# Moving bias splits, a weight difference, the velocity beta and two softmax products from VectorE to GpSimd

## What was changed

GpSimd takes over from VectorE the difference of biases and of weights, the split of the bias rows, the addition of beta to the token rows, and the softmax product of the first two pairs. The high and middle parts of the biases are read as the upper halves of the f32 words, so that VectorE's and ScalarE's rounded copies go. The velocity rows take two operations with two inputs and a scalar instead of four, both ahead of the first pair's scores. VectorE takes the third pair's phases ahead of the second pair's statistics. The second pair's product and the third pair's `shift` change places in its list. ScalarE takes all sines and then the table of the exponential ahead of the first transposed copy. TensorE's filler matmuls ahead of the third transposition go from four to one. (Cut: the declarations of semaphores.)

```diff
@@ -126,8 +126,8 @@
 
         rw = sb("rw", [BIAS_ROWS, 3 * D + D + E])
         rest = sb("rest", [BIAS_ROWS, 3 * D + E])
-        part = sb("part", [BIAS_ROWS, 3 * D + E], BF16)
-        second = sb("second", [BIAS_ROWS, 3 * D + E], BF16)
+        bias_high = rw.bitcast(BF16).rearrange("p (n two) -> p n two", two=2)[:, D:, 1]
+        bias_mid = rest.bitcast(BF16).rearrange("p (n two) -> p n two", two=2)[:, :, 1]
         bias3 = sb("bias3", [BIAS_ROWS, 3 * D + E], BF16)
         b_zv, b_proj, b_gate = bias3[:, 0:2 * D], bias3[:, 2 * D:3 * D], bias3[:, 3 * D:]
         w1_sb = sb("w1_sb", [P, E, F + FC])
@@ -155,6 +155,7 @@
         rstd = sb("rstd", [P, TILES + 1, 1])
         rstd2 = sb("rstd2", [P, TILES, 1])
         vn = sb("vn", [P, D])
+        h_beta = sb("h_beta", [P, D])
 
         attention = sb("attention", [P, 6, TILES, D])
         x1, x1T, hx, zs, att, attT = (attention[:, i] for i in range(6))
...
@@ -404,6 +408,20 @@
                                     allow_small_or_imprecise_dtypes=True)
                 ins.then_inc(ties_set, 1)
 
+            pool.wait_ge(ties_set, 2)
+            pool.wait_ge(rw_in, 16)
+            row = rw[:, D:]
+            pool.tensor_tensor(rw[:, D:2 * D], rw[:, 0:D], rw[:, D:2 * D], ALU.subtract).then_inc(bias_row, 1)
+            pool.wait_ge(bias_row, 1)
+            pool.tensor_tensor(rest[:, :], row, bias_high, ALU.subtract).then_inc(bias_rest, 1)
+            pool.wait_ge(bias_rest, 1)
+            pool.tensor_tensor(bias3[2 * QUARTER:, :], rest[2 * QUARTER:, :], bias_mid[2 * QUARTER:, :],
+                               ALU.subtract).then_inc(bias_low, 1)
+            pool.wait_ge(bias_low, 1)
+            pool.wait_ge(w_in, 16)
+            pool.tensor_tensor(w[:, D:2 * D], w[:, 0:D], w[:, D:2 * D], ALU.subtract).then_inc(wz_done, 1)
+            pool.wait_ge(wz_done, 1)
+
             n_var = [0]
 
             def inverse_root(n, at, m, r):
@@ -426,11 +444,28 @@
             pair_root(PAIR_ORDER[0], mv, rstd)
             pair_root(PAIR_ORDER[1], mv, rstd)
             inverse_root(HALF, slice(TILES, TILES + 1), mv, rstd)
+            pool.wait_ge(scale_in, 16)
+            pool.wait_ge(h_added, 1)
+            t, n = NOTES_AND_VEL, HALF
+            pool.tensor_tensor(h_beta[0:n, :], h[0:n, t, :], vel_gb[0:n, 1, :], ALU.add).then_inc(beta_added, 1)
             pool.wait_ge(x1_done, 2)
             residual(0, PAIR_ORDER[0])
+            pair_root(PAIR_ORDER[2], mv, rstd)
+            pool.wait_ge(x1_done, 3)
             residual(1, PAIR_ORDER[1])
-            pair_root(PAIR_ORDER[2], mv, rstd)
             residual(2, PAIR_ORDER[2])
+
+            def share(i, g):
+
+                a = slice(2 * g, 2 * g + 2)
+                pool.wait_ge(pv_done, i + 1)
+                pool.wait_ge(zrec_done, i + 1)
+                pool.tensor_tensor(att[:, a, :].rearrange("p t (h d) -> p t h d", d=DH),
+                                   pv[:, a, :].rearrange("p t (h d) -> p t h d", d=DH),
+                                   zrec[:, a, :, :].broadcast_to([P, 2, H, DH]), ALU.mult).then_inc(att_done, 1)
+
+            share(0, PAIR_ORDER[0])
+            share(1, PAIR_ORDER[1])
             for g in PAIR_ORDER:
                 pair_root(g, mv2, rstd2)
 
@@ -503,12 +538,14 @@
 
             sines(0)
 
-            act.wait_ge(bias_part, 1)
-            act.activation(bias3[0:QUARTER, :], part[0:QUARTER, :], ACT.Copy)
+            act.wait_ge(bias_row, 1)
+            act.activation(bias3[0:QUARTER, :], bias_high[0:QUARTER, :], ACT.Copy).then_inc(bias_copied, 1)
+            sines(1)
             act.wait_ge(bias_rest, 1)
-            act.activation(second[2 * QUARTER:, :], rest[2 * QUARTER:, :], ACT.Copy).then_inc(bias_second, 1)
-            sines(1)
-            act.activation(bias3[QUARTER:2 * QUARTER, :], rest[QUARTER:2 * QUARTER, :], ACT.Copy).then_inc(bias_done, 1)
+            act.activation(bias3[QUARTER:2 * QUARTER, :], bias_mid[QUARTER:2 * QUARTER, :], ACT.Copy
+                           ).then_inc(bias_copied, 1)
+            sines(2)
+            act.activation(scratch[:, 2:3], zeros[0:1, 0:1], ACT.Exp)
 
             def x1T_copy(i, g):
                 act.wait_ge(x1T_ps, i + 1)
@@ -527,10 +564,7 @@
                 act.wait_ge(h2T_ps, i + 1)
                 act.activation(h2T[:, 2 * g:2 * g + 2, :], ps_turn[g], ACT.Copy).then_inc(h2T_done, 1)
 
-            x1T_copy(0, PAIR_ORDER[0])
-            sines(2)
-            act.activation(scratch[:, 2:3], zeros[0:1, 0:1], ACT.Exp)
-            for step, i in ((x1T_copy, 1), (exps, 0), (exps, 1), (x1T_copy, 2), (attT_copy, 0), (exps, 2),
+            for step, i in ((x1T_copy, 0), (x1T_copy, 1), (exps, 0), (exps, 1), (x1T_copy, 2), (attT_copy, 0), (exps, 2),
                             (attT_copy, 1), (attT_copy, 2), (h2T_copy, 0), (h2T_copy, 1), (h2T_copy, 2)):
                 step(i, PAIR_ORDER[i])
 
@@ -625,7 +659,8 @@
             pe.matmul(ps_vel, vel_hid, vel_w2, start=True, stop=True).then_inc(vel_out, 1)
             keep_warm(4)
             pe.wait_ge(consts_set, 1)
-            pe.wait_ge(bias_done, 2)
+            pe.wait_ge(bias_copied, 2)
+            pe.wait_ge(bias_low, 1)
 
             def x1_turn(i, g):
                 if i == 0:
@@ -650,7 +685,10 @@
 
             def att_turn(i, g):
                 keep_warm(1)
-                pe.wait_ge(att_done, i + 1)
+                if i < 2:
+                    pe.wait_ge(att_done, i + 1)
+                else:
+                    pe.wait_ge(last_att_done, 1)
                 for t in range(2):
                     mm = pe.transpose(ps_turn[g][:, t, :], att[:, 2 * g + t, :], ident)
                 mm.then_inc(attT_ps, 1)
@@ -682,7 +720,7 @@
                     mm.then_inc(gate_done, 1)
 
             def idle(i, g):
-                keep_warm((1, 4)[i])
+                keep_warm(1)
 
             def gate_weights(i, g):
 
@@ -917,10 +955,11 @@
                 a = slice(2 * g, 2 * g + 2)
                 dve.wait_ge(zsum_done, i + 1)
                 dve.reciprocal(zrec[:, a, :, :], zsum[:, a, :, :]).then_inc(zrec_done, 1)
-                dve.wait_ge(pv_done, i + 1)
-                dve.wait_ge(zrec_done, i + 1)
-                dve.tensor_tensor(heads(att[:, a, :]), heads(pv[:, a, :]), wide(zrec[:, a, :, :]),
-                                  ALU.mult).then_inc(att_done, 1)
+                if i == 2:
+                    dve.wait_ge(pv_done, i + 1)
+                    dve.wait_ge(zrec_done, i + 1)
+                    dve.tensor_tensor(heads(att[:, a, :]), heads(pv[:, a, :]), wide(zrec[:, a, :, :]),
+                                      ALU.mult).then_inc(last_att_done, 1)
 
             def stat2(i, g):
 
@@ -936,56 +975,45 @@
                 norm(h2, mv2, rstd2, x2, x2_done, g)
 
 
-            dve.wait_ge(rw_in, 16)
-            then(dve.tensor_tensor(rw[:, D:2 * D], rw[:, 0:D], rw[:, D:2 * D], ALU.subtract))
-            row = rw[:, D:]
-            dve.tensor_copy(part[:, :], row).then_inc(bias_part, 1)
             fraction(0)
-            dve.wait_ge(bias_part, 1)
-            dve.tensor_tensor(rest[:, :], row, part[:, :], ALU.subtract).then_inc(bias_rest, 1)
             fraction(1)
             dve.wait_ge(sines_done, 1)
             dve.wait_ge(emb_in, 16)
             stat1(0, PAIR_ORDER[0])
-            dve.wait_ge(bias_second, 1)
-            dve.tensor_tensor(bias3[2 * QUARTER:, :], rest[2 * QUARTER:, :], second[2 * QUARTER:, :],
-                              ALU.subtract).then_inc(bias_done, 1)
+            fraction(2)
             dve.wait_ge(sines_done, 2)
             stat1(1, PAIR_ORDER[1])
             norm1(0, PAIR_ORDER[0])
-            dve.wait_ge(w_in, 16)
-            dve.tensor_tensor(w[:, D:2 * D], w[:, 0:D], w[:, D:2 * D], ALU.subtract).then_inc(wz_done, 1)
-            fraction(2)
-
-            n = HALF
+
+            n, t = HALF, NOTES_AND_VEL
+            g = PAIR_ORDER[2]
             dve.wait_ge(vel_out, 1)
             then(dve.bn_stats(stats[0:n, TILES, :], ps_vel[0:n, :]))
             dve.bn_aggr(mv[0:n, TILES, :], stats[0:n, TILES, :]).then_inc(var_done, 1)
-
-            g = PAIR_ORDER[2]
             dve.wait_ge(sines_done, 3)
-            then(dve.tensor_tensor(h[:, 2 * g:2 * g + 2, 0:HALF], h[:, 2 * g:2 * g + 2, 0:HALF],
-                                   ps_phase[g][:, :, D:], ALU.add))
+            dve.tensor_tensor(h[:, 2 * g:2 * g + 2, 0:HALF], h[:, 2 * g:2 * g + 2, 0:HALF],
+                              ps_phase[g][:, :, D:], ALU.add).then_inc(h_added, 1)
+            dve.wait_ge(scale_in, 16)
+            dve.wait_ge(var_done, 3)
+            scaled = tick(dve.scalar_tensor_tensor(vn[0:n, :], ps_vel[0:n, :], mv[0:n, TILES, 0:1], vel_gb[0:n, 0, :],
+                                                   ALU.subtract, ALU.mult))
             norm1(1, PAIR_ORDER[1])
             root_ready()
-            then(dve.tensor_scalar(vn[0:n, :], ps_vel[0:n, :], mv[0:n, TILES, 0:1], rstd[0:n, TILES, :],
```

(25 more changed lines are left out.)

## The computation

```python
def tok_ref(tokens, ...):          # token number -> row of 128; five ranges of tokens
    ...
    out = where(cat, token_emb[safe_idx], 0); out = where(time, t_emb, out)
    out = where(note, p_emb, out); out = where(vel, v_emb, out); out = where(dur, d_emb, out)
    # t_emb, d_emb: [n * lin_w + lin_b, sin(n * w + b)]; p_emb: sines and cosines
    # v_emb: e = gelu(v * w1 + b1) @ w2.T + b2; g * (e - mean(e)) / sqrt(var(e) + 1e-5) + beta

def attn_ref(x, W_qkv, b_qkv, W_proj, b_proj):
    ...
    attn = softmax((q - k) * SCALE, axis=-1)     # over the 16 elements of a head, token by token
    out = attn * v
    ...
    return x + (out @ W_proj + b_proj)

def ffn_ref(x, Ws, bs, W1, b1, W2, b2):
    probs = softmax(xt @ Ws + bs); prob_max = max(probs); routes = argmax(probs)
    y = gelu(xt @ W1[e] + b1[e]) @ W2[e] + b2[e]  # of the expert e = routes
    return y * prob_max

h = tok_ref(x)                                     # x: 32 x 128 token numbers below 668
h = h + attn_ref(layernorm(h)); h = h + ffn_ref(layernorm(h))
```

## The kernel as it stood

| what | value |
|---|---|
| median of 3 runs | 86.87 us (86.06 to 96.22) |
| profiled execution, its own time | 85.66 us |
| span of the profile | 83.9 us |
| TensorE busy | 73.0 us, 87% |
| VectorE busy | 51.4 us, 61% |
| GpSimd busy | 47.4 us, 57% |
| ScalarE busy | 35.3 us, 42% |

### Profiler output for the unedited kernel

How to read it: one execution, slowest core, us unless ns; L and a number is a source line. 1 busy time by engine, 2 the same in 40 slices (tenths; PEclk the granted TensorE clock), 3 DMA queues, 4 the chain that set the end, 5 groups by cost and what they waited for, 6 DMA issues and landing times.

```text
span 83.9 us, 2130 instructions
## 1 busy us (share of the span) xinstructions
PE 73.0 (87%) x711; PEld 61.3 (73%) x711; DVE 51.4 (61%) x181; ACT 35.3 (42%) x101; POOL 47.4 (57%) x76
## 2 busy tenths in 40 slices
PE   4999997588899569699999999999999999999800
PEld 1394373254694328599999998999999999999700
DVE  1388969889999995942834777787899920000000
ACT  3985373113342741652565666666504120202110
POOL 7606482430088882877787878774000878778720
PEclk9999999999999999999999999999999999999999
DMA  1777899999400000011107000012110325363744
GB/s 34 147 263 264 328 426 441 423 414 399 169 8 0 0 0 1 32 46 54 42 6 195 1 4 8 0 32 63 32 37 10 125 70 185 129 218 73 279 144 169
DMA packets 5586, 11.05 MB, mean 132 GB/s; under 512 B 1448, under 2 KB 3692, under 8 KB 5192
## 3 DMA queue, kind: packets, MB, share of 16 engines
q1 hardware_dynamic: 3770, 8.39, 27.4%
q0 software_dynamic: 1008, 1.14, 5.6%
q10 hardware_dynamic: 798, 1.38, 4.4%
HBM read 8.07 MB, written 2.84 MB: 130 GB/s over the span
## 4 chain that ended last, share of the span: by engine, by line
PE 48%; DVE 20%; POOL 14%; issue 8%; ACT 2%; DMA 2%; POOLq 2%; DVEq 0%
PE ps L769 15%; POOL attention L478 13%; PE ps L778 12%; PE ps L612 6%; PE ps L743 5%; PE ps L647 3%; PE ps L621 3%; DVE stats L875 2%; DVE x L883 2%; DMA table_rows<-acc 2%; POOLq L102 1%; DVE wide_rows L930 1%; PE ps L635 1%; ACT act_hid L570 1%; DVE mv L878 1%
## 5 line engine op out<-in xcount | busy, mean ns | idle before, releaser
L478 POOL DMA_INDIRECT attention<-table_rows,tok_place x12 | 11.9, 991 | 10.7 <-DMA table_rows<-acc 7.4
L570 ACT ACTIVATE act_hid<-ps,w_now 128x128 f32<-128x128 f32 x44 | 12.6, 369 | 7.8 <-PE ps L769 7.8
L470 POOL DMA_INDIRECT tok_place<-row_places,tok x12 | 12.7, 1062 | 3.7 <-issue 3.7
L778 PE MATMUL ps<-w_sb,act_hid 128*128 (+1 forms) x104 | 13.8, 275 | 0.0
L769 PE MATMUL ps<-xT,w_now 128*128 x88 | 12.0, 279 | 0.9 <-ACT xT L563 0.7
L778 PEld LDWEIGHTS ps<-w_sb,act_hid 128*128 128x128 f32 x104 | 12.7, 192 | 0.0
L612 PE MATMUL ps<-zeros 128*128 128x512 bf16 x31 | 11.1, 468 | 1.2 <-DVE zeros L858 1.2
L769 PEld LDWEIGHTS ps<-xT,w_now 128*128 128x128 f32 x88 | 10.7, 192 | 1.3 <-issue 1.2
L797 PE MATMUL ps<-acc,pick 128*128 128x128 bf16 x100 | 9.9, 220 | 0.0
L797 PE MATMUL ps<-tab_rest,pick 128*128 128x128 bf16 x100 | 9.7, 218 | 0.0
L797 PE MATMUL ps<-tab_low,pick 128*128 128x128 bf16 x100 | 9.6, 218 | 0.0
(11 more groups left out here) (162 smaller groups left out, 134.9 us busy)
## 6 DMA issues: line engine op xcount, KB each, us to landing
w_sb<-w SPq DMA_DIRECT2D x1, 2064.0 KB, 12.7
w_sb<-w SPq DMA_DIRECT2D x1, 2048.0 KB, 17.1
mm_in<-x_mm SPq DMA_DIRECT2D x1, 1280.0 KB, 8.1
out<-attention ACTq DMA_DIRECT2D x5, 256.0 KB
b_sb<-b SPq DMA_DIRECT2D x1, 512.0 KB, 17.9
out<-attention SPq DMA_DIRECT2D x2, 256.0 KB
acc<-rows_by_expert SPq DMA_DIRECT2D x1, 390.0 KB, 3.3
table_rows<-acc SPq DMA_DIRECT2D x5, 64.0 KB
```

The lines of the kernel that those rows point to most:

```text
L470: pool.indirect_dma_start(out=tok_place[:, j:j + 1], out_offset=None, in_=row_places.ap()[:, :], in_offset=bass.IndirectOffsetOnAxis(ap=to ...
L478: pool.indirect_dma_start(out=got[:, j, :], out_offset=None, in_=table_rows.ap()[:, :], in_offset=bass.IndirectOffsetOnAxis(ap=tok_place[: ...
L570: act.activation(act_hid[:, b % 2, c, :], ps_hid[b % 2][:, c, :], ACT.Gelu, bias=w1_step[b][:, F + c:F + c + 1]).then_inc(gelu_done, 1)
L778: mm = pe.matmul(ps_y[b % 2], act_hid[:, b % 2, c, :], w2_sb[:, one(b, experts[b]), c, :], start=(c == 0), stop=(c == FC - 1))
```

## On the chip

Run time went down by 2.8%.

The changed kernel takes 84.63 us (median of 20 runs, 83.21 to 87.03) where the kernel before takes 86.03 us; the ratio is 0.9724, 95% interval 0.9675 to 0.9773, so about 0.0276 x 86 = 2.4 us. In some executions TensorE's granted clock falls in part of the span, and these are longer, so the ratio is taken from the runs within 1.5% of the fastest of their kernel. Only 4 of the 20 runs of the changed kernel lie at 83.2 to 83.4 us.

A forecast was written before the change was run, and what follows sets the result against it. To about 25 us the three pairs pass through VectorE in order, alternating with TensorE; the chain is TensorE's up to 12.4 us. Gains less give-back sum to 0.8 us on some 86.4 us: 85.7 us predicted, 84.7 to 86.8 us.

The forecast's parts named there:

- the velocity rows behind the first shift: VectorE, 13.28 to 15.01 us: velocity work behind the first pair's shift claimed to lie on the path; moving it gains 0.55 us.
- the second shift would then start at 14.45 us: VectorE, second pair's shift: claimed to start at about 14.45 us instead of 15.01 us, after scores ending at 14.40 us; 0.55 us gained.
- the prediction's case: VectorE, second pair's shift: claimed start at about 14.45 us, behind TensorE's second scores ending at 14.40 us.
- 85.7 us would come out: Whole kernel: forecast time after a gain of 0.8 us, 1%, on undisturbed runs of some 86.4 us.
- The base of the sum: Whole kernel before the change: undisturbed runs taken as some 86.4 us, from which the 0.8 us gain was counted.
- most of the 2 us taken from VectorE: VectorE up to 12.4 us: more than 2 us of work removed, mostly hidden already because the chain there is TensorE's.
- the third pair would no longer wait for its root: VectorE at 16.13 us: the third pair's root would be long ready, removing a wait of 0.24 us.
- the second product's leaving the list: VectorE at 20.02 us: the 0.42 us product leaves ahead of the third pair's sums, up to 0.3 us more gained.
- GpSimd's times: GpSimd: 0.70 us per 128x256 sum against VectorE's 0.42 us, first product ending near 18.2 us; 0.1 to 0.3 us given back.
- the third pair's phases: VectorE: two phases of 0.42 us claimed to cost the first normalised pair about 0.2 us, hidden behind filler matmuls.

## Looking back

### Why the prediction was right in direction and wrong in size

The main cause of the 2.8% (ratio 0.9724) is VectorE's list between the first shift (the operation that takes the largest value from a pair's scores, once TensorE has them) and the third pair's normalisation: in the undisturbed trace of the changed kernel (83.32 us) that normalisation starts at 14.09 us instead of 16.13 us, and everything behind moves by about the same 2 us. Two parts of the change make it: the velocity rows move ahead of the first shift, and the bias split and the weight difference leave VectorE, which gives them the room. With the velocity rows alone put back behind the first shift the kernel kept only 0.8% (ratio 0.9918), with the bias split and the weight difference alone put back on VectorE only 1.05% (0.9895), and with both put back, and the four filler matmuls so that the third pair's scores kept the upper clock, nothing (0.9994, 0.9953 to 1.0034). How the gain divides between the two is not shown, since the traces with one part put back ran scores at the lower level of TensorE's clock.

The clock decides how much of this an execution gets: the new list can use its room only if the second pair's scores end early. It is most of the reason why the size came out so far from the 1% forecast.

Point by point:

- That the velocity rows behind the first shift are what lies on the path: right. They and the third pair's statistics filled VectorE from 13.28 to 15.01 us before.
- That the second shift would then start at 14.45 us, right behind scores that end at 14.40 us: wrong, and this is the term of the sum that was mis-sized. It was 0.55 us in the prediction and 1.72 us in the undisturbed trace (15.01 to 13.29 us). The 14.40 us came from one trace, in which TensorE ran the first pair's scores at its lower level (1.96 us). In the kernel before, VectorE came to the second shift later than that end, so the end was not binding and nothing there showed that it can move. In the undisturbed trace of the changed kernel the first scores took 1.12 us and the second ended at 13.25 us, just ahead of VectorE, which came from the first shift without a wait and started at 13.29 us. With the velocity rows put back, the first scores started at the same 10.31 us but took 1.96 us, and the second ended at 14.25 us: so 1.0 us of the difference is the clock's. From this I estimate that the changed kernel, with only the first scores at the lower level, would start the second shift near 14.3 us, which is nearly the prediction's case; no trace of it shows that.
- That 85.7 us would come out: the traced execution that took 85.74 us is no support for it. There both pairs' scores ran at the lower level, the second shift waited until 14.85 us, and only 0.16 us was gained at that place; the agreement is luck. The base of the sum, 86.4 us, was 0.4 us above the 86.03 us measured for the kernel before, and 86.4 less 0.8 is 85.6.
- That most of the 2 us taken from VectorE ahead of 12.4 us was hidden behind TensorE already: wrong for the changed order. Once velocity rows, third statistics and third phases stand ahead of the first shift, that stretch is VectorE's: in the undisturbed trace the chain of waits passes from TensorE to VectorE at 5.5 us, not at 12.4 us. With the split back there, the first shift came 0.72 us later and the first transposition 0.64 us later, and the best runs took 84.80 us instead of 83.2 us. The split pays for the room that the velocity rows take.
- That the third pair would no longer wait for its root: right; 0.24 us of wait before, none after.
- That the second product's leaving the list gives up to 0.3 us: the lead grows from 2.05 us at the third shift to 2.24 us at the second statistics, which fits. No run put the products back alone, so this is not shown.
- That GpSimd's times give 0.1 to 0.3 us back: too much, as far as the trace shows. A product took 0.60 us, and the split ended 0.44 us before the first root. What GpSimd does hold up is VectorE's velocity rows: VectorE waits 0.72 us for the sum of beta and the token rows, in time that is now on the path.
- That the third pair's phases, moved ahead of the second pair's statistics, cost the first normalised pair 0.2 us: it came 0.06 us earlier (8.29 us, 8.35 us before), as the split is gone; with the split back, it started at 8.93 us.

So the range failed at one number read from another engine's row at one level of the clock, and at a saving called hidden in the old order and not looked at in the new one.

The clock explains the difference between the two traces of the changed kernel, 83.32 and 85.74 us, and its seven runs at a mean granted clock of 1.0, two of them with four fillers instead of one, all took 83.2 to 83.4 us. The kernel before gains nothing by a mean of 1.0: in one series its runs at 0.953 and 0.954 took 85.90 and 85.52 us, those at 1.0 took 85.88 to 86.04 us. It is not immune: its runs at 0.97 to 0.98 took up to 87.3 us there. Why the level falls in one execution and not in another stays open, and so does what the kernel before would take with its first scores at the upper level: neither of its two traces, with and without early fillers, has them so, and its first shift waited 0.58 us for them.

### What to carry to other kernels

When work is taken from ahead of a point and other work is moved there, size the two together: a saving that was hidden in the old order becomes the room that the moved work needs. Before an end of another engine is used as the new limit, check at which level of TensorE's clock its rows ran (the duration of matmuls of one shape tells), and give the sum for both levels. A kernel that no longer hides TensorE behind VectorE can be faster and spread more: 83.21 to 87.03 us here, against 85.54 to 87.25 us and a single 96.22 us before.

### What the runs showed of the hardware

The moment at which TensorE reaches its upper level is not fixed by the program. In the kernel before TensorE is busy without a gap from 1.18 us, yet 512-column fillers are 0.43 us apart until about 12.5 us, and 0.21 us apart from 15.46 us. In the changed kernel the level rose at about 10.3 us in one execution: the fillers from 7.29 us took 1.91 us, the scores from 10.31 us 1.12 us. In another the four fillers at 6.01 us already took 1.03 us; then TensorE waited 1.53 us (7.03 to 8.56 us), in that wait the granted clock fell to 0.5, and it came back near 14.8 us. The Trainium skill, "TensorE: Matmul & The Clock Gate", section "What's actually happening", says that the number of matmuls run at the lower level differs from run to run of one kernel; the two traces of the changed kernel agree.

The granted clock on the profile's page reads full in the first slices of every trace here, also where the matmuls' durations show the lower level. With the bias split put back on VectorE the mean is 1.000 although the second scores took 2.08 us instead of 1.13 us. A row's duration is the safer sign.

VectorE's operation with two tensors from SBUF (two inputs and a scalar) took 0.69 us on 64x128 at 10.94 us in the changed kernel, beside GpSimd's residual (10.77 to 11.49 us). The same operation on the same shape with one tensor from PSUM took 0.34 us at 9.37 us, and additions of two SBUF tensors of that shape took 0.28 us before, with GpSimd idle. No run separated the inputs from GpSimd's work. The Trainium skill, "SBUF — State Buffer", section "Who interferes with whom", says that a VectorE instruction with two SBUF inputs contends with a GpSimd instruction that reads SBUF; the row agrees with that, and does not prove it.
